# Three blocks with f32 MLP inputs, and another order of the work in the fill

**Trace summary.** How to read it: one execution, slowest core, us unless ns; L and a number is a source line. 1 busy time by engine, 2 the same in 40 slices (tenths; PEclk the granted TensorE clock), 3 DMA queues, 4 the chain that set the end, 5 groups by cost and what they waited for, 6 DMA issues and landing times.

```text
span 747.0 us, 19352 instructions
## 1 busy us (share of the span) xinstructions
PE 693.2 (93%) x6006; PEld 286.9 (38%) x6006; DVE 691.1 (93%) x1231; ACT 559.9 (75%) x1281; POOL 527.1 (71%) x653
## 2 busy tenths in 40 slices
PE   3369999999999999999999999999999999999974
PEld 3113344344443444444444344443433443444322
DVE  7488999999999999999999999999999999999974
ACT  3248888887788888887888888888887788888741
POOL 5586888778876887688768876887678877887100
PEclk8569999999999999999999999999999999999997
DMA  5411211121112111121212111211121111111000
GB/s 131 111 37 44 47 32 29 41 46 28 27 42 45 30 29 43 26 46 28 43 27 48 30 43 24 47 29 43 27 48 29 30 34 40 27 28 28 12 1 23
DMA packets 45821, 28.49 MB, mean 38 GB/s; under 512 B 23298, under 2 KB 43940, under 8 KB 45720
## 3 DMA queue, kind: packets, MB, share of 16 engines
q1 hardware_dynamic: 31402, 19.43, 9.7%
q0 software_dynamic: 13312, 6.84, 6.2%
q10 hardware_dynamic: 1006, 0.96, 0.5%
HBM read 22.46 MB, written 4.74 MB: 36 GB/s over the span
## 4 chain that ended last, share of the span: by engine, by line
PE 88%; DVE 4%; issue 2%; DMA 2%; ACT 1%; POOL 1%; ACTq 0%; DVEq 0%; SPq 0%; POOLq 0%
PE ps L1058 16%; PE ps L978 14%; PE ps L996 13%; PE ps L985 9%; PE ps L1038 8%; PE ps L966 6%; PE ps L1014 5%; PE ps L1051 4%; PE ps L1045 3%; PE ps L956 3%; PE ps L1026 3%; PE ps L940 2%; DVE p_s L751 2%; PE ps L1006 2%; ACT v_s L528 1%
## 5 line engine op out<-in xcount | busy, mean ns | idle before, releaser
L374 POOL DMA_INDIRECT xs<-in_xp,src_i x416 | 400.3, 962 | 115.5 <-issue 104.5
L751 DVE TENSOR_TENSOR p_s<-ps,h 128x2048 f32<-128x2048 f32 x104 | 238.3, 2292 | 22.5 <-PE ps L1058 21.3
L789 DVE TENSOR_TENSOR z_s<-ps,h 128x2048 f32<-128x2048 f32 x104 | 237.3, 2281 | 1.2 <-PE ps L1014 1.2
L528 ACT CAST v_s<-ps 128x512 bf16<-128x512 f32 x312 | 182.3, 584 | 49.3 <-PE ps L978 43.8
L1058 PE MATMUL ps<-f,w_f 32*128 32x512 f32 x832 | 119.6, 642 | 4.1
L996 PE MATMUL ps<-z_s,w_z 128*32 128x512 f32 x832 | 111.7, 609 | 2.5 <-DVE z_s L789 2.5
L978 PE MATMUL ps<-p_s,sum_m 128*32 128x512 f32 x832 | 112.5, 609 | 0.6 <-DVE p_s L751 0.5
L494 ACT COPY f<-ps 128x512 f32<-128x512 f32 x104 | 60.9, 586 | 41.5 <-PE ps L966 41.5
L985 PE MATMUL ps<-v_s,less 128*128 128x512 bf16 x208 | 81.1, 390 | 2.8 <-ACT v_s L528 2.6
L1038 PEld LDWEIGHTS ps<-ident,u 128*128 128x128 f32 x416 | 44.1, 142 | 87.3 <-issue 87.3
L416 POOL TENSOR_TENSOR along<-fe,r 128x192 f32<-128x192 f32 x104 | 54.2, 521 | 32.5 <-ACT fe L506 25.9
(11 more groups left out here) (129 smaller groups left out, 854.5 us busy)
## 6 DMA issues: line engine op xcount, KB each, us to landing
emb<-e_dram SPq DMA_DIRECT2D x309, 30.0 KB
xs<-in_xp,src_i POOLq DMA_INDIRECT x416
e_dram<-e_part SPq DMA_DIRECT2D x7, 360.0 KB, 3.3
e_in<-in_emb SPq DMA_DIRECT2D x8, 240.0 KB, 2.9
window<-x_dram SPq DMA_DIRECT2D x104, 7.9 KB
eo_all<-in_vec_t SPq DMA_DIRECT2D x1, 528.0 KB, 5.3
x_dram<-eo_all SPq DMA_DIRECT2D x1, 525.0 KB
place<-place_dram SPq DMA_DIRECT2D x26, 20.0 KB
```

The source lines that it names most:

```text
L374: nc.gpsimd.indirect_dma_start(xs_r[n][:, t, :], None, xp, bass.IndirectOffsetOnAxis(src_i[:, m * T + t:m * T + t + 1], axis=0)).then_inc( ...
L528: nc.scalar.copy(v_s[:], v_ps).then_inc(v_step, 1)
L751: nc.vector.tensor_tensor(p_s[:], ps[:, 0:4, :], h1_r[m % 2][:].unsqueeze(1).to_broadcast([128, 4, BE]), ALU.mult).then_inc(p_done, 1)
L789: nc.vector.tensor_tensor(z_s[:], ps[:, 0:4, :], h2_r[k % 3][:].unsqueeze(1).to_broadcast([128, 4, BE]), ALU.mult).then_inc(z_done, 1)
```

**Starting point.**

| | us |
|---|---|
| median of 3 runs | 749.16 |
| the profiled execution's own time | 748.78 |
| its span | 747.0 |
| TensorE busy | 693.2 (93%) |
| VectorE busy | 691.1 (93%) |
| ScalarE busy | 559.9 (75%) |
| GpSimd busy | 527.1 (71%) |
| one first product `p_s` on VectorE (x104) | 2.29 |
| one matmul group `w_f` (8 matmuls) at the lower clock, from 35.97 | 2.09 |
| two starts of that group at the full clock, one block apart | 62.12, 68.61 |
| third first product starts | 56.88 |
| VectorE splitting `w1` for the hidden layers, five operations from 17.77 | to 20.37 |
| VectorE's constants `less`, `rep_m` (from `of_group`), from 21.55 | to 25.09 |
| the last store of the node table lands, first window load is issued | 18.23 |
| the directions' rest: square 1.29, sum 1.25, reciprocal 2.35, two multiplies 0.74 and 0.71, three more | 2.12 together |

**Task.**

```python
def _mlp(emb, w1, w2):
    h = jax.nn.relu(emb @ w1 / jnp.sqrt(jnp.float32(w1.shape[0])))
    return h @ w2 / jnp.sqrt(jnp.float32(w2.shape[0]))
r = edge_vec / jnp.linalg.norm(edge_vec, axis=1, keepdims=True)
sh1 = SQRT3 * r
xs, xd = (x[edge_src], x[edge_dst])
s1 = jnp.concatenate([xs[:, :8], xd[:, :8]], axis=1)
v1 = jnp.concatenate([xs[:, 8:].reshape(E, 8, 3), xd[:, 8:].reshape(E, 8, 3)], axis=1)
w = _mlp(emb, fc1_w1, fc1_w2)          # Wss, Wvv, Wsv, Wvs, each (E, 16, 8)
vdot1 = jnp.einsum('euk,ek->eu', v1, sh1) / SQRT3
s_t = a1 * (jnp.einsum('eu,euw->ew', s1, Wss) + jnp.einsum('eu,euw->ew', vdot1, Wvv))
v_t = a1 * (jnp.einsum('eu,euw->ew', s1, Wsv)[:, :, None] * sh1[:, None, :] + jnp.einsum('euk,euw->ewk', v1, Wvs))
w2 = _mlp(emb, fc2_w1, fc2_w2)         # the same again: scal, gates, vecs
edge_out = jnp.concatenate([jnp.tanh(scal), (vecs * jnp.tanh(gates)[:, :, None]).reshape(E, 24)], axis=1)
agg = jax.ops.segment_sum(edge_out * norm[:, None], edge_dst, num_segments=num_nodes)
x = _layernorm(x + agg, axis=-1)       # edge_dst is sorted; emb is (E, 10), x is (3125, 32)
```

**Change tried.** Blocks 0 to 2 take the MLP inputs and `w1` as f32 straight from the inputs (`e_whole`, `w_whole`), so that their hidden layers don't read `e_dram`. The parts of the first twelve blocks are still made, later: the subtractions move from GpSimd to VectorE and the store to SyncE. In the fill the node table's parts come ahead of some place rows, the first three window bases are read earlier, and GpSimd gathers blocks 0 and 1 whole before it waits for anything else. Blocks 2 to 5 are gathered after the directions of blocks 1 to 3. The constants and the directions' rest move to other steps: `w1`'s split from the fill to step 0, the late constants from step 0 to 2, the rest's eight operations from steps -2, -2, 0, 0, 0, 1, 1, 1 to 0, 1, 3, 3, 3, 4, 4, 4.

```diff
+        e_whole = early(32 + HID, WHOLE * BE).rearrange("p (b e) -> p b e", b=WHOLE)
+        w_whole = early(32 + HID, 128)
...
             def load_window(m):
                 if m >= 3:
                     sp.wait_ge(rows_done, m - 2)
-                base = sp.value_load(bases[0:1, m:m + 1], min_val=0, max_val=N - 1)
+                    base = sp.value_load(bases[0:1, m:m + 1], min_val=0, max_val=N - 1)
+                else:
+                    base = first_bases[m]
...
             sp.dma_start(src_i[:, 0:TA], src_t[:, 0:TA]).then_inc(src_loaded, 16)
+            sp.dma_start(bases[:], bases_row).then_inc(bases_loaded, 16)
+            sp.dma_start(w2a_s, w2a).then_inc(w2a_loaded, 16)
+            for n in range(2):
+                sp.dma_start(e_whole[32 * n:32 * n + HID], emb[0:WHOLE * HID].rearrange("(b h) e -> h b e", h=HID)
+                             ).then_inc(whole_loaded, 16)
+                sp.dma_start(w_whole[32 * n:32 * n + HID], w1[0:HID, n, :]).then_inc(whole_loaded, 16)
             load_super(0)
-            sp.dma_start(w1_s, w1).then_inc(weights_loaded, 16)
-            sp.dma_start(w2a_s, w2a).then_inc(weights_loaded, 16)
-            sp.dma_start(bases[:], bases_row).then_inc(bases_loaded, 16)
+            sp.dma_start(w1_s, w1).then_inc(w1_loaded, 16)
             sp.wait_ge(zeroed, 1)
             sp.dma_start(x_dram[N:N + WIN, :, :], no_rows[:]).then_inc(x_stored, 16)
+            sp.wait_ge(bases_loaded, 16)
+            first_bases = [sp.value_load(bases[0:1, m:m + 1], min_val=0, max_val=N - 1) for m in range(3)]
             sp.wait_ge(place_step, 4)
             of_blocks = place_dram.rearrange("n (b e) -> b n e", b=NB)
             sp.dma_start(of_blocks[0:FIRST], place_part[0:FIRST]).then_inc(place_stored, 16)
@@ -323,23 +337,21 @@
                 sp.dma_start(x_dram[0:N, :, :].rearrange("(p m) n c -> p m n c", p=P)[top:bottom], x_part[top:bottom]
                              ).then_inc(x_stored, 16)
             sp.dma_start(of_blocks[FIRST:NB], place_part[FIRST:NB]).then_inc(place_stored, 16)
-            sp.wait_ge(bases_loaded, 16)
             sp.wait_ge(x_stored, 48)
             load_window(0)
             load_window(1)
-            sp.wait_ge(emb_zeroed, 1)
             load_window(2)
-            load_emb(1)
             sp.dma_start(vt[:, TA:TILES, :], vec_t[:, TA:TILES, :]).then_inc(vect_rest_loaded, 16)
             load_window(3)
-            sp.dma_start(src_i[:, TA:TILES], src_t[:, TA:TILES]).then_inc(src_loaded, 16)
-            load_emb(2)
             sp.wait_ge(place_stored, 32)
             load_places(1)
-            sp.dma_start(w_z[:].rearrange("p n c -> p (n c)"), w2b).then_inc(weights_loaded, 16)
+            sp.dma_start(src_i[:, TA:TILES], src_t[:, TA:TILES]).then_inc(src_loaded, 16)
+            sp.dma_start(w_z[:].rearrange("p n c -> p (n c)"), w2b).then_inc(w2b_loaded, 16)
             sp.dma_start(wgt_s[:], wgt).then_inc(wgt_loaded, 16)
             sp.dma_start(dst_i[:], dst_t).then_inc(dst_loaded, 16)
             load_places(2)
+            store_super(0)
+            sp.wait_ge(emb_zeroed, 1)
...
-            gather(0, 0, 3)
-            rest_of_emb(0, 0)
-            gather(0, 3, T)
+            gather(0, 0, T)
+            gather(1, 0, T)
...
                 pool.sem_inc(rows_final, NB)
-                rest_of_emb(0, 1)
-                gather(1, 0, 2)
                 pool.wait_ge(r4_ready, 1)
                 for i in STEPS:
                     if i < 1:
                         if real(i + 3):
                             directions(i + 3)
-                        if i == -3:
-                            gather(1, 2, T)
-
-                        if i == -3:
-                            gather(2, 0, T)
-                        if i == -2:
-                            gather(3, 0, 2)
-                        if i == -1:
-                            gather(3, 2, T)
-                        if i >= -1:
-                            gather(i + 5, 0, T)
+                        if i >= -2:
+                            gather(i + 4, 0, T)
+                        if i == 0:
+                            gather(5, 0, T)
                     else:
...
             part_of_x(0)
             act.wait_ge(place_ready, 1)
             nc.scalar.copy(place_part[:, 0, :], place_f).then_inc(place_step, 1)
+            part_of_x(1)
             act.wait_ge(place_ready, 2)
             nc.scalar.copy(place_part[:, 1, :], place_sq).then_inc(place_step, 1)
-            part_of_x(1)
+            part_of_x(2)
             part_of_emb(0, 0)
-            part_of_x(2)
-            part_of_emb(0, 1)
             act.wait_ge(n2_ready, 1)
             nc.scalar.activation(nrm_t[:, 0:TA], n2_t[:, 0:TA], ACT.Sqrt).then_inc(norm_ready, 1)
-            act.wait_ge(e_part_ready, PARTS)
-            act.dma_start(e_dram[:, 0:SB * HID, :].rearrange("n r e -> r n e"), e_part[0:SB * HID]).then_inc(e_stored, 16)
             copy_oht(0)
-            act.wait_ge(emb_zeroed, 1)
-            act.wait_ge(e_stored, 16)
-            for first in (0, 32, 64):
-                act.dma_start(emb_r[0][first:first + PARTS * HID], e_dram[:, 0:HID, :]).then_inc(emb_loaded[0], 16)
             for i in STEPS:
                 if real(i):
...
-                if i == -1:
+                if i == 2:
                     act.wait_ge(n2_ready, 2)
                     nc.scalar.activation(nrm_t[:, TA:TILES], n2_t[:, TA:TILES], ACT.Sqrt).then_inc(norm_ready, 1)
...
+                if i == -2:
+                    part_of_emb(0, 1)
...
+            def rest_of_emb(n):
+                rows = SB * HID
...
+            rest_of_x(0)
             nc.vector.tensor_tensor(place_sq, place_f, place_f, ALU.mult).then_inc(place_ready, 1)
-            rest_of_x(0)
-            link(nc.vector.tensor_scalar(bad, place_f, float(WIN), None, ALU.is_ge))
+            dve.wait_ge(x_rest_ready, 1)
+            rest_of_x(1)
             dve.wait_ge(place_step, 3)
             nc.vector.tensor_tensor(place_part[:, 2, :], place_sq, place_part[:, 1, :], ALU.subtract).then_inc(place_step, 1)
-
+            link(nc.vector.tensor_scalar(bad, place_f, float(WIN), None, ALU.is_ge))
             link(nc.vector.scalar_tensor_tensor(out=bad, in0=place_f, scalar=0.0, in1=bad, op0=ALU.is_lt, op1=ALU.add))
             nc.vector.tensor_reduce(ext[0:NB], bad, AX.X, ALU.add).then_inc(misfit_parts, 1)
-            dve.wait_ge(x_rest_ready, 1)
-            rest_of_x(1)
             link(directions(0, 0, TA))
             directions(1, 0, TA).then_inc(n2_ready, 1)
...
-            dve.wait_ge(weights_loaded, 32)
-            link(nc.vector.tensor_copy(w_first[:], w1_s))
-            link(nc.vector.tensor_tensor(w1_s, w1_s, w_first[:], ALU.subtract))
-            link(nc.vector.tensor_copy(w1_mid, w1_s))
-            nc.vector.tensor_copy(w_first[32:64], w1_mid[32:64]).then_inc(weights_ready, 1)
-            nc.vector.tensor_tensor(w_first[64:96], w1_s[64:96], w1_mid[64:96], ALU.subtract).then_inc(weights_ready, 1)
+            dve.wait_ge(w2a_loaded, 16)
             link(nc.vector.tensor_scalar(w_f[:], w2a_s[:, 1, :], c1 * SQRT3, None, ALU.mult))
             nc.vector.scalar_tensor_tensor(out=w_f[:], in0=w2a_s[:, 0, :], scalar=c1, in1=w_f[:], op0=ALU.mult,
                                            op1=ALU.add).then_inc(weights_ready, 1)
             link(nc.vector.tensor_reduce(sel_w[:], ident[:].rearrange("p (j c) -> p c j", j=16), AX.X, ALU.add))
             link(nc.vector.memset(sum_m[:, 3:4, :], 0.0))
             nc.vector.tensor_copy(sum_m[:, 0:3, :], sel_w[:].unsqueeze(1).to_broadcast([128, 3, 8])).then_inc(consts_ready, 1)
-            link(nc.vector.tensor_reduce(of_group[:], ident[:].rearrange("p (g c) -> p g c", g=4), AX.X, ALU.add))
...
+            rest_of_emb(0)
+
+            def repeat_constants():
+                link(nc.vector.tensor_reduce(of_group[:], ident[:].rearrange("p (g c) -> p g c", g=4), AX.X, ALU.add))
...
+            def first_weights():
+                dve.wait_ge(w1_loaded, 16)
+                link(nc.vector.tensor_copy(w_first[:], w1_s))
+                link(nc.vector.tensor_tensor(w1_s, w1_s, w_first[:], ALU.subtract))
+                link(nc.vector.tensor_copy(w1_mid, w1_s))
+                nc.vector.tensor_copy(w_first[32:64], w1_mid[32:64]).then_inc(weights_ready, 1)
+                nc.vector.tensor_tensor(w_first[64:96], w1_s[64:96], w1_mid[64:96], ALU.subtract).then_inc(weights_ready, 1)
+
+            def second_weights():
+                dve.wait_ge(w2b_loaded, 16)
                 link(nc.vector.tensor_scalar(w_z[:], w_z[:], c2, None, ALU.mult))
                 nc.vector.tensor_scalar(w_z[:, 0, 16:24], w_z[:, 0, 16:24], SQRT3, None, ALU.mult).then_inc(weights_ready, 1)
+
+            def late_constants():
+
                 nc.vector.tensor_copy(iota[:], iota_i[:]).then_inc(consts_ready, 1)
                 dve.wait_ge(dst_loaded, 16)
```

(66 more changed lines are left out.)

**Outcome.** About level: a run takes 0.43% more time than it did.

| | before | after |
|---|---|---|
| median, us | 749.17 (10 runs) | 752.21 (10 runs) |
| ratio | | 1.0043, interval 1.003 to 1.0055 |
| profiled execution's own time, us | 748.78 | 749.48 |
| its span, us | 747.0 | 747.7 |
| first product starts: 1st, 2nd, 3rd, 4th, us | 38.13, 49.00, 56.88, 63.31 | 29.03, 41.48, 49.00, 60.91 |

The account below looks back on a forecast made before the run. TensorE and VectorE fill the unchanged loop, 6.5 us a block, so the end moves with the fill. The sixth product at 45 + 19.5 + 7.5 = 72 us against 76.4 saves 4.4 us: 744.5 us, range 740.5 to 748.5.

Parts of the forecast that it names:

- The sum: Start of the sixth product: 45 + 19.5 + 7.5 = 72 us, against 76.4 before, so 4.4 us less.
- the term for VectorE's late work: Steps 2 to 4: clearing and neighbours 4 us, reciprocal and multiplies 3.8, then 2.1, counted as 7.5 us of delay.
- The first step: Fill: blocks 0 and 1 gathered early, both waits gone, so the first product starts at 29 us instead of 38.
- the hidden layers in f32: TensorE in the fill: f32 hidden layers cost a few tenths of a us each while it waits anyway.
- a cycle of gathers: Gathers of blocks 2 to 4 behind directions: 8.5 us a block, products 2 and 3 at about 36.5 and 45.
- The way to the other side: TensorE idles at 30 to 55 us, lower clock longer, holds steps 1 to 4: 751 us; slower had chance 0.07.

**Why the prediction was wrong.**

The kernel was forecast 4.7 us faster, at 744.5 us, and is 3.0 us slower, at 752.21 against 749.17. The main cause is the new division of VectorE's late work, the late constants and the rest of the directions, over steps in which both products already run. With only that put back at its steps of before, the changed kernel took 748.13 us instead of 752.81 in a repeat beside it, 4.7 us less, which undoes the slowdown (0.9979 of the kernel before, interval 0.9959 to 1.0). With only the late constants back at step 0 it took 750.47 us. The second cause is the f32 hidden layers of the first three blocks. With the late work back and these layers done as bf16 on the upper half of each number, the kernel took 744.56 us, 0.9936 of the kernel before where 0.9979 had been reached with f32.

The sum put the start of the sixth product at 72 us, and it came at 78.77, 6.8 us later, and at 80.45 in a second profile of the same kernel (76.63 before). In the first profile 4.0 us of the 6.8 had arisen up to the third product, where the sum had no term for TensorE's own work, and 2.8 us behind it, where the term for VectorE's late work was too small. Step by step:

- The first step said that the first product would start at 29 us instead of 38, since gathers and window loads no longer wait. It starts at 29.03. This was right.
- It said that the hidden layers in f32 cost TensorE a few tenths of a microsecond each "while it waits anyway". This step failed. At the lower clock they took 2.0 us each against 0.4 to 0.6 in bf16, and TensorE was not waiting: all of the chain from 31.4 to 41.5 us is its own work. With bf16 layers as the only edit the second product came at 37.9 instead of 41.65. The time was 751.41, which the intervals don't part from the kernel after, because the fourth product waited for VectorE and GpSimd all the same. With the late work out of the way the same edit was worth 3.1 us in the step to the third product.
- It said that a cycle of gathers, 8.5 us a block, sets the second and third product, at 36.5 and 45. They came at 41.48 and 49.00, in the second profile at 41.65 and 51.04. The gathers behind the directions exist: the third block's rows land only at 30.6, ScalarE copies them ahead of an operand (`ohs`) that TensorE needs, and TensorE waits for that until 31.4. But from there on 10 us of TensorE's work at the lower clock followed, 4.0 of them f32 hidden layers, which the sum had not counted.
- It counted 7.5 us of delay from VectorE's late work in steps 2 to 4. The mechanism was right and the size too small: the three steps from the third to the sixth product took 29.8 us (49.00 to 78.77) against 3 x 6.49 at the steady rhythm, 10.3 too long. What was missing is the order inside step 2, which ends in the fourth product. There VectorE waits until 56.18 for GpSimd's directions, which had queued behind eight gathers of two blocks and three of the next; the 4 us of constants come after this wait and so could not use the idle time. Put at step 0, they fell into 5.5 us in which VectorE waited for TensorE, and the second product started no later (41.43). But the clock then stayed at the lower level through the next step, and the fourth product came no sooner, at 61.51. So by the profiles the constants' own share of the 4.7 us isn't shown.
- The way to the other side was named: TensorE idles between 30 and 55 us, is granted the lower clock longer and holds steps 1 to 4, and the time is 751 us. The time came near that, but for the most part by another path. Up to 41.5 us TensorE did hold, though it was busy and not idle, and the full clock came at 43 us, as in the kernel before (42). Steps 2 to 4 were held by VectorE.

What the clock did was in part a consequence of the late work. From 60 to 90 us the granted clock was full in the profiles of all four kernels that have that work at the steps of before (the kernel before, and the changed one with it put back, alone, with spare matmuls and with bf16 layers). It fell in all five profiles of kernels that have the directions' rest at steps 3 and 4, to means of 0.77 to 0.94, after TensorE had stood idle for VectorE. Much of the 3.0 us goes with this: the middle execution had a mean granted clock of 0.960 against 0.965 before. At one and the same mean clock of 0.969, the highest that either reached, two executions of the kernel after took 749.33 and 749.48 us and four of the kernel before 747.85 to 748.60, some 1.3 us apart instead of 3.0. The clock alone was not taken away: 32 spare matmuls in TensorE's idle times of the fill raised it at 32 us instead of 43, but it fell again at 42, and the time was 752.77.

Left open is how much of the remaining loss lies in the gathers: with late work back and bf16 hidden layers the first product starts 8.5 us sooner than in the kernel before (29.62 against 38.13) and the seventh only 4.5 (78.86 against 83.34). In that kernel the second product waits for 9.3 us of VectorE's work at step 0 (from 32.5 to 41.8): `w1`'s split, which the change had moved there from the fill, the constants and the directions. Moving the split or the gathers was not tried.

**What to carry to other kernels.**

An earlier first block is worth only what the busiest engine can pass on: before work is moved out of the fill, count for each later step whether the engine that takes it has idle time at the place in its program where it goes, not in the step as a whole. Work ahead of the last wait of a step can be free, and the same work behind it adds to the step. Nor is a step that becomes shorter a gain yet: here another engine took longer in the step beside it. And cost the matmuls of a fill at the clock that its rows show: an f32 matmul that saved a load took about four times its bf16 form here, 2.00 us against 0.53, and that just where TensorE ran at half speed.

**What the runs showed of the hardware.**

TensorE can be busy for long and stay at the lower of its two clocks, 1.2 and 2.4 GHz, granted 0.50 and 1.00 in the rows. In the changed kernel with the late work put back and 32 spare matmuls in the fill it was busy for 14.95 us of the 15 from 18 to 33 with 0.50 granted, and for 10.00 of 10 from 46 to 56, also at 0.50. The eight matmuls on `w_f` took 2.0 to 2.1 us at the lower clock and 1.14 at the full one. The Trainium skill (TensorE: Matmul & The Clock Gate, section "Part 1: The HAM clock gate (the "warmup" mystery)") says that "the default state is throttled, and activity releases the throttle". In this trace the full clock did come, at 33 us, but only behind a stretch of 15 us in which the trace has TensorE busy throughout.

Two executions of one kernel differ too. In both profiles of the kernel after the clock rose between 42 and 44 us. In one it fell again at 47, although TensorE had been busy without a break from 44 us on, and in the other it held; the third product started at 51.04 and 49.00.
